# A routed expert layer with room for every token under each expert: places and scatters block by block, one load per tile

## What was changed

The scratch array gets 2048 rows for each expert and 2944 rows for tiles that hold no token, 19328 rows of 544 bytes. The base row of an expert is then fixed, so a block's places need only the counts of the tiles up to this block. Logits, choice, count, places and scatters are made for each of the four blocks in turn. Where an expert's tiles begin among the 23, and so the row of each tile, is computed at the end; SyncE loads 23 registers and issues one load for each tile, at most six in flight. The clearing of the array, now about 10.5 MB, is issued at the start of the recurrence, and not after it. Two of the eight weight splits go from the last stage into the recurrence's last steps. Matmuls that stood between the logits only to keep TensorE busy are gone; the 44 of `KEPT` are as they were.

```diff
@@ -76,7 +76,8 @@
...
 F_ROW = 2 * F0
-X1_LOADS = (0, 1, 3, 7, 12, 17, NT1)
+CAP = (TOKENS + P - 1) // P * P
+XS_ROWS = E1 * CAP + NT1 * P
...
@@ -291,10 +292,10 @@
...
         ID = D
-        PADS = NT1
+        PADS = XS_ROWS // P
         xs_words = xs.rearrange("p t n -> p (t n)")
-        blank = xs_words[:, 0:ID]
-        pad_ids = xs_words[:, ID:ID + PADS * (XR - ID)].bitcast(I32).rearrange("p (u n) -> p u n", u=PADS)
+        blank = xs_words[:, 0:XR]
+        pad_ids = xs_words[:, XR:XR + 2 * PADS].bitcast(I32).rearrange("p (u n) -> p u n", u=PADS)
...
@@ -1379,8 +1381,17 @@
...
                 sp.dma_start(f_raw[:, half, :], f_in[half].rearrange("e p n -> p e n")).then_inc(sg("f_in"), 16)
+            sp.wait_ge(sg("numbers"), NUMBERS + 2)
+            rows = xs_dram.rearrange("(u p) n -> p u n", p=P)
+            sp.dma_start(rows, blank.rearrange("p (u n) -> p u n", u=1).broadcast_to([P, PADS, XR])
+                         ).then_inc(sg("xs_clear"), 16)
+            sp.wait_ge(sg("xs_clear"), 16)
+            sp.dma_start(rows[:, :, ID:ID + 2].bitcast(I32), pad_ids).then_inc(sg("xs_clear"), 16)
         def rec_pool(pool):
+            pool.wait_ge(sg("routed"), NBLK + 1)
+            pool.memset(blank, 0.0).then_inc(sg("numbers"), 1)
+            pool.iota(pad_ids, [[P, PADS], [0, 2]], base=TOKENS, channel_multiplier=1).then_inc(sg("numbers"), 1)
             normed(pool, "ln3", 1)
...
@@ -1418,7 +1429,8 @@
...
-        LOW_FIRST, LOW_AHEAD = 1, 7
+        LOW_FIRST = 3
+        LOW_BEHIND = {0: (3,), 1: (4, 5), 2: (6, 7), 3: ()}
...
@@ -1578,9 +1590,11 @@
...
                                    ).then_inc(sg("f_high"), 1)
-                if isinstance(t, int) and t == SEQ + 1:
                     act.wait_ge(sg("f_in"), 32)
                     f_high(act, 0)
+                if isinstance(t, int) and t == SEQ + 1:
+                    f_high(act, 1)
+                    f_high(act, 2)
                 if isinstance(t, int) and t in (SEQ + 2, SEQ + 3):
...
@@ -1677,8 +1691,10 @@
...
                     store_low(1, n1 - 1, v)
-                if isinstance(t, int) and t == SEQ + 2:
+                if isinstance(t, int) and t == SEQ:
                     dve.tensor_tensor(centre1, ident, mean_mat[:, :], ALU.subtract).then_inc(sg("centre1"), 1)
+                if isinstance(t, int) and t in (SEQ + 1, SEQ + 2):
+                    f_low(dve, t - SEQ - 1)
                 if isinstance(t, int) and t in (SEQ + 3, SEQ + 4):
...
@@ -1705,27 +1721,32 @@
...
-        ROWS1_BANK = (5, 6, 2, 3)
-        PREFIX1, EXPERT1 = bank[4], bank[0]
+        ROWS1_BANK = FC_BANK
+        COUNT_BANK = (7, 4, 5, 6)
+        LOGITS1 = [bank[b][0:SEQ, 0:QUARTER * E1] for b in COUNT_BANK]
+        PREFIX1 = [bank[b][0:SEQ, 2 * QUARTER * E1:(3 * QUARTER + (b == COUNT_BANK[-1])) * E1] for b in COUNT_BANK]
+        EXPERT1 = bank[7]
         EW1 = TILES * E1
...
         TURN_AHEAD1, DOWN_LAG1 = 2, 2
-        x1_load = [next(g for g in range(len(X1_LOADS) - 1) if i < X1_LOADS[g + 1]) for i in range(NT1)]
+        def fetched1(i):
+            return 16 * (W_FETCHES[i % EARLY] + 2 + i // EARLY)
         def last_sp(sp):
-            sp.wait_ge(sg("numbers"), NUMBERS + 2)
...
+            sp.wait_ge(sg("route_dve"), AFTER["expert1"])
+            row_of = [nc.values_load(expert1_at[0:1, 2, i:i + 1], engines=(mybir.EngineType.SP,), min_val=0,
+                                     max_val=XS_ROWS - P,
+                                     skip_runtime_bounds_check_because="rows of an expert's tiles, or of the rest's")
+                      for i in range(NT1)]
             sp.wait_ge(sg("x1_out"), 16 * TILES)
-            for g in range(len(X1_LOADS) - 1):
-                i, n = X1_LOADS[g], X1_LOADS[g + 1] - X1_LOADS[g]
-                sp.dma_start(xs[:, i:i + n, :], xs_dram[i * P:(i + n) * P, :].rearrange("(u p) n -> p u n", p=P)
-                             ).then_inc(sg(f"fetched{g}"), 16)
+            for i in range(NT1):
+                if i >= EARLY:
+                    sp.wait_ge(sg(f"fetched{i % EARLY}"), fetched1(i - EARLY))
+                sp.dma_start(xs[:, i, :], xs_dram[bass.ds(row_of[i], P), :]).then_inc(sg(f"fetched{i % EARLY}"), 16)
             sp.wait_ge(sg("y1_out"), 16 * NT1)
...
@@ -1738,17 +1759,14 @@
...
             pool.wait_ge(sg("centred"), NORM["ln4"] + NBLK)
-            pool.memset(blank, 0.0).then_inc(sg("numbers"), 1)
-            pool.iota(pad_ids, [[P, PADS], [0, XR - ID]], base=TOKENS, channel_multiplier=1
-                      ).then_inc(sg("numbers"), 1)
             pool.iota(xrow[:, :, ID:XR].bitcast(I32), [[SEQ, TILES], [0, XR - ID]], base=0, channel_multiplier=1
...
             pool.wait_ge(sg("numbers"), NUMBERS + 4)
-            pool.wait_ge(sg("route_dve"), AFTER["slot"])
             for t in range(TILES):
                 if t % QUARTER == 0:
+                    pool.wait_ge(sg("route_dve"), AFTER["slot"] + 2 * (t // QUARTER))
                     pool.wait_ge(sg("x16_low"), NBLK + t // QUARTER + 1)
...
@@ -1777,38 +1795,45 @@
...
             pe.wait_ge(sg("fg_in"), 48)
-            for t in range(TILES):
...
+            def logits_of(j):
+                normed(pe, "ln4", j + 1)
+                for u in range(QUARTER):
+                    t = j * QUARTER + u
+                    mm = pe.matmul(LOGITS1[j][:, u * E1:(u + 1) * E1], xn[:, t * SEQ:(t + 1) * SEQ], fg_w,
+                                   start=True, stop=True, skip_group_check=True)
+                mm.then_inc(sg("f_logits"), 1)
             def rows_of(j):
...
-            rows_of(0)
...
+            def prefix_of(j):
+                pe.wait_ge(sg("route_dve"), AFTER["taken1"] + 2 * j)
+                tiles = QUARTER + (j == NBLK - 1)
+                first, out = j * QUARTER, PREFIX1[j]
+                pe.matmul(out, const16[0:SEQ, K_BEFORE:K_BEFORE + SEQ], taken1[:, first * E1:(first + tiles) * E1],
+                          start=True, stop=False, skip_group_check=True)
+                for t in range(first + tiles - 1):
+                    to = max(t + 1 - first, 0)
+                    mm = pe.matmul(out[:, to * E1:tiles * E1], const16[0:SEQ, K_ALL:K_ALL + SEQ],
+                                   taken1[:, t * E1:(t + 1) * E1].rearrange("p (z e) -> p z e", z=1).broadcast_to(
+                                       [SEQ, tiles - to, E1]), start=False, stop=t == first + tiles - 2,
+                                   skip_group_check=True)
+                mm.then_inc(sg("route_pe"), 1)
+            for j in range(NBLK):
+                logits_of(j)
+                rows_of(j)
+                prefix_of(j)
             pe.wait_ge(sg("route_dve"), AFTER["expert1_f"])
-            for a in range(2):
+            for a in range(3):
                 mm = pe.transpose(EXPERT1[0:1, a * SEQ:(a + 1) * SEQ], expert1_f[:, 1 + a:2 + a], ident[0:SEQ, 0:SEQ])
...
             def turn(i):
-                pe.wait_ge(sg(f"fetched{x1_load[i]}"), 16 * (W_FETCHES[x1_load[i]] + 2))
+                pe.wait_ge(sg(f"fetched{i % EARLY}"), fetched1(i))
                 if i >= 2:
...
@@ -1950,7 +1975,7 @@
...
             first_halves()
-            f_low(dve, 0)
+            f_low(dve, LOW_FIRST - 1)
             dve.wait_ge(sg("deviation"), STAGES["ln4"])
...
@@ -1970,49 +1995,62 @@
...
-            for e in range(LOW_FIRST, LOW_AHEAD):
-                f_low(dve, e)
             taken_tiles = taken1[:, 0:EW1].rearrange("p (t e) -> p t e", t=TILES)
-            dve.wait_ge(sg("f_logits"), 1)
+            dve.tensor_scalar(row_base, const[0:SEQ, C_PRI:C_PRI + E1], -float(CAP), float(E1 * CAP), ALU.mult, ALU.add)
+            def across(v):
+                return v.rearrange("p (z e) -> p z e", z=1).broadcast_to([SEQ, QUARTER, E1])
+            def along(v):
+                return v.rearrange("p (t z) -> p t z", z=1).broadcast_to([SEQ, QUARTER, E1])
+            def choose(j):
+                ts = slice(j * QUARTER, (j + 1) * QUARTER)
+                dve.wait_ge(sg("f_logits"), j + 1)
+                link(dve, dve.tensor_tensor(logit[:, ts], LOGITS1[j].rearrange("p (t e) -> p t e", t=QUARTER),
+                                            across(fg_b), ALU.add))
+                link(dve, dve.tensor_reduce(best[:, 0, ts], logit[:, ts], AX, ALU.max))
+                link(dve, dve.tensor_tensor(chosen[:, ts], logit[:, ts], along(best[:, 0, ts]), ALU.is_equal))
+                link(dve, dve.tensor_tensor(chosen[:, ts], chosen[:, ts], across(const[0:SEQ, C_PRI:C_PRI + E1]), ALU.mult))
+                link(dve, dve.tensor_reduce(best[:, 1, ts], chosen[:, ts], AX, ALU.max))
+                dve.tensor_tensor(taken_tiles[:, ts], chosen[:, ts], along(best[:, 1, ts]), ALU.is_equal
+                                  ).then_inc(sg("route_dve"), 1)
+            def slots(j):
+                ts = slice(j * QUARTER, (j + 1) * QUARTER)
+                dve.wait_ge(sg("route_pe"), AFTER["prefix1"] + j)
```

(45 more changed lines are left out.)

## The program it belongs to

```python
h = h + recurrence(layernorm(h))
xf = layernorm(h)                       # 2016 tokens, 128 values each
logits = xf @ Wg + bg                   # 8 experts
idx = argmax(logits, axis=-1)
for e in range(8):
    y = relu(xf @ W1[e] + b1[e]) @ W2[e] + b2[e]
    out = where((idx == e)[:, None], y, out)
h = h + out
```

## The kernel as it stood

| What | Value |
|---|---|
| time, median of 3 runs | 1059.58 us (1054.39 to 1059.93) |
| the profiled execution: its time / its span | 1058.06 us / 1056.2 us |
| TensorE busy / VectorE busy / ScalarE busy / GpSimd busy | 861.4 / 754.2 / 519.5 / 360.3 us |
| mean granted TensorE clock | 0.915 |
| 970 to 985 us: TensorE busy, VectorE busy, granted clock | 5.83 us, 8.50 us, 0.60 |
| 985 to 1000 us: TensorE busy, VectorE busy, granted clock | 11.34 us, 0.00 us, 0.72 |
| 1000 to 1020 us: TensorE busy, ScalarE busy, granted clock | 15.64 us, 14.83 us, 0.91 |
| TensorE's transposes of the 23 tiles waited for tile loads | 4.2 us, in 5 times |

### One profiled run, no edit

The page is one execution under the profiler, slowest core; times in us unless marked ns, Lnnn a source line. Parts: engine busy times, 40 slices in busy tenths (PEclk is TensorE's granted clock), DMA queues, the critical chain, the costliest instruction groups (busy, mean ns, idle before and its releaser), DMA issues.

```text
span 1056.2 us, 44652 instructions
## 1 busy us (share of the span) xinstructions
PE 861.4 (82%) x17239; PEld 681.1 (64%) x17239; DVE 754.2 (71%) x3032; ACT 519.5 (49%) x1605; POOL 360.3 (34%) x565
## 2 busy tenths in 40 slices
PE   4667777538778878786689999999999999998485
PEld 2346553414555555554389999999999999985253
DVE  4448986797655556555788888888888888877143
ACT  0446666505544545454445555555555555545082
POOL 0315764575555655663011111111111111100653
PEclk9778998558999999999799999999999999999686
DMA  7600004121122222222600000000000000002222
GB/s 251 265 17 1 1 1 158 59 65 38 41 66 68 65 67 65 66 44 61 207 5 2 0 0 0 0 0 0 0 0 0 0 0 0 0 2 61 59 78 104
DMA packets 30137, 50.64 MB, mean 48 GB/s; under 512 B 7969, under 2 KB 19161, under 8 KB 30074
## 3 DMA queue, kind: packets, MB, share of 16 engines
q1 hardware_dynamic: 23578, 36.95, 10.7%
q0 software_dynamic: 6496, 12.84, 4.5%
HBM read 38.40 MB, written 11.38 MB: 47 GB/s over the span
## 4 chain that ended last, share of the span: by engine, by line
PE 41%; issue 4%; DVE 3%; ACT 1%; DMA 1%; SPq 0%; POOL 0%; DVEq 0%; POOLq 0%; ACTq 0%
PE quad L1456 19%; PE bank L1456 16%; PE quad L1471 1%; PE bank L1471 1%; PE quad L1848 1%; PE quad L1845 1%; DVE post L1616 1%; DVE post L1655 0%; ACT post L1567 0%; PE bank L1815 0%; DVE post L1624 0%; PE bank L1444 0%; DVE post L1630 0%; DVE post L1644 0%; DMA post<-x_scratch 0%
## 5 line engine op out<-in xcount | busy, mean ns | idle before, releaser
L1456 PE MATMUL quad<-post,area 128*128 128x32 f16 (+1 forms) x7520 | 236.8, 182 | 3.2 <-DVE post L1661 2.1
L1456 PEld LDWEIGHTS quad<-post,area 128*128 128x128 f16 x7520 | 216.7, 96 | 17.4 <-DVE post L1661 9.3
L1456 PE MATMUL bank<-post,area 128*128 128x32 f16 (+1 forms) x6260 | 192.7, 180 | 5.3 <-DVE post L1661 3.7
L1456 PEld LDWEIGHTS bank<-post,area 128*128 128x128 f16 x6260 | 175.5, 96 | 18.2 <-DVE post L1661 4.3
L1409 POOL COPY post<-post 128x32 f32 (+1 forms) x126 | 28.8, 228 | 340.7 <-DVE post L1661 340.7
L1553 ACT ACTIVATE post<-post 128x96 f32<-128x96 f32 x252 | 71.4, 283 | 130.3 <-DVE post L1616 130.3
L885 POOL DMA_INDIRECT y_scratch<-area x78 | 77.1, 988 | 84.0 <-DVE area L1272 73.8
L1616 DVE TENSOR_REDUCE post<-quad 128x96 f32<-128x192 f32 x378 | 99.8, 264 | 2.9 <-PE quad L1456 2.6
L1616 DVE TENSOR_REDUCE post<-bank 128x96 f32<-128x192 f32 x378 | 99.3, 263 | 2.4 <-PE bank L1456 1.2
L974 PE MATMUL quad<-w0s,area 128*128 x312 | 60.4, 274 | 47.3 <-DVE area L1272 47.3
L1567 ACT ACTIVATE post<-post 128x32 f32<-128x32 f32 x252 | 57.8, 229 | 64.7 <-DVE post L1630 64.7
(11 more groups left out here) (328 smaller groups left out, 1808.1 us busy)
## 6 DMA issues: line engine op xcount, KB each, us to landing
w0s<-in_w SPq DMA_DIRECT2D x12, 768.0 KB
area<-in_rec SPq DMA_DIRECT2D x7, 640.0 KB
post<-y_scratch SPq DMA_DIRECT2D x8, 504.0 KB
area<-in_w SPq DMA_DIRECT2D x4, 768.0 KB
area<-in_f SPq DMA_DIRECT2D x2, 1024.0 KB, 7.5
area<-in_patches SPq DMA_DIRECT2D x1, 1488.4 KB
x_scratch<-post SPq DMA_DIRECT2D x1, 1472.0 KB, 7.2
area<-in_taps SPq DMA_DIRECT2D x1, 1350.0 KB
```

The source lines that it names most:

```text
L1456: mm = pe.matmul(at[0][:, at[1] + out.start:at[1] + out.stop], rec_w[:, w, s, m * P:(m + 1) * P], operand, start=False, stop=False, skip_g ...
```

## On the chip

The kernel now needs 2.9% more time.

The changed kernel took 1089.01 us (median of 10 runs, 1086.01 to 1094.86) against 1058.96 us before (median of 10 runs, 1053.66 to 1062.56). The ratio is 1.0291, with a 95% interval of 1.0264 to 1.0318: 2.9% slower. The profiled execution has a span of 1089.1 us, 32.9 us more than the 1056.2 us of before.

What follows compares the result with a forecast made beforehand. The bound was the chain of choice, places, sixteen scatters and tile loads; 7 us gained there was nearly all given back behind offsets, registers and idle matmuls, leaving 1.5 to 2 us: 1058 us, range 1052.5 to 1063.5 us.

Steps and rivals of the forecast that it cites:

- The clearing of 10.5 MB goes under the recurrence, whose DMA queues are idle, and costs nothing: At the recurrence: clearing the scratch array was to be hidden there and add no time.
- Scatters that start near 3 us behind the last normalizing multiply and end 7 us earlier: GpSimd behind the recurrence: sixteen scatters start near 971 us and end near 992 us, 7 us earlier than before.
- About 21 us of VectorE from the multiply until the tiles' offsets are there: VectorE after 967.6 us: small steps, weight splits and waits take about 21 us, so offsets come near 989 us.
- Some 2 us for 23 register loads: Between the tiles' offsets and the idle matmuls: loading 23 registers was guessed at some 2 us.
- The 44 idle matmuls come last and give back what the scatters gain: TensorE ahead of the first tile: idle matmuls end near 1003 us, giving back nearly all of the 7 us.
- TensorE doesn't wait for loads in its first tiles, 1.5 to 2 us less: First expert tiles: all tiles already lie in SBUF, so TensorE's load waits go, saving 1.5 to 2 us.
- The strongest way to a slower kernel: Behind the recurrence: VectorE needs 25 us, register loads 4 us, TensorE starts at 1009 us; about 1065 us in all.

## Afterwards

### Why the prediction was wrong

The prediction was that the change makes the kernel neither faster nor slower (1058 us, at most 1063.5 us). It took 1089.01 us against 1058.96 us. The main cause is the clearing of the large scratch array under the recurrence, which was put at nothing and made the recurrence 22.8 us longer; behind the recurrence another 10.5 us were lost, most of it to register loads that had been put at 2 us. Step by step:

- **"The clearing of 10.5 MB goes under the recurrence, whose DMA queues are idle, and costs nothing": wrong, and the main cause of the slowdown.** The recurrence was judged by its queues alone. Its matmuls took 452.4 us and not 429.6 us, 22.8 us of the 32.9 us by which the span grew. With nothing but the two transfers added to the kernel before, the same stretch took 453.8 us. It is two costs. The 10.5 MB of zeros alone, sent at the recurrence's start, made it 12.7 us longer; at step 40 of its 126 the same zeros moved at 281 GB/s beside undisturbed steps (109 VectorE operations in 20 us, against 109 and 110 in the kernel before). The 19328 numbers of 8 bytes alone, sent at step 40, made it 11.1 us longer, though they are 0.15 MB.
- What sets the first steps apart is the code on its way: in the changed kernel 9 instruction packets moved between 530 and 570 us, beside 18225 packets of the clears, and from 600 to 900 us none. In the slow steps TensorE stood four times for 1.4 to 2.4 us, 8.3 us in all, with nothing to wait for, and in the same steps of the kernel before not once. Each of the four ends 1.2 to 1.5 us behind the end of an instruction packet of 16 KB, one packet to each. Nine such packets move around the recurrence's start. The last of them had moved 38.0 us behind the first matmul in the kernel before and 50.5 us behind it with the zeros alone: 12.5 us later, beside a recurrence 12.7 us longer. By these times TensorE waited for its code; no run takes the fetch away to test it. The Trainium skill ("Runtime: NRT & Kernel Launch", Instruction fetch mechanics) says that each sequencer fetches its instructions in blocks of 16 KiB through a DMA queue of its own, and that the cost of it is mostly hidden. The trace agrees on one of its two instruction queues, whose packets are of 16 KB (5 of them made 0.08 MB); those of the other are of 8 KB. The fetch was hidden in the kernel before, which had no such stand, and was not with zeros on the same DMA engines.
- Why tiny pieces slow the engines at a time when no code moves stays open. With the numbers alone VectorE stood three times, 5.0 us in all, for a semaphore whose setter the trace doesn't name, and the granted clock fell to 0.50 for 10 us; what share each of the two has isn't shown. The Trainium skill ("DMA: Bandwidth & Descriptors", Specifications) says that transfers of pieces under 512 bytes are read, modified and written; no run here shows whether that happens. The pieces moved at 6 GB/s against 281 GB/s for pieces of 544 bytes, but as many pieces took about 27 us against about 42 us, so the low rate is mostly their size, and the standing engines don't follow from it.
- **Scatters that start near 3 us behind the last normalizing multiply and end 7 us earlier: right at the start, and too much at the end.** The first started 3.7 us behind it. The last ended 26.7 us behind it instead of 31.2 us, 4.5 us sooner; GpSimd had stood 3.1 us for the last block's places, which the sum had put at zero.
- **About 21 us of VectorE from the multiply until the tiles' offsets are there: 25.2 us** (990.2 to 1015.4 us). The steps took what they should, 0.19 us each. One wait was mis-sized: 4.4 us for the last block's count, whose matmuls end by the trace 3.8 us before VectorE goes on. TensorE's granted clock was 0.50 from 995 us on, and its ends are modelled, so what filled these 3.8 us is open. In two of four executions with this same code ahead of the offsets it took 22.6 and 22.8 us, so the miss is 1.6 to 4.2 us, by the execution.
- **Some 2 us for 23 register loads, called a guess: 8.5 us, 0.37 us each, the largest miss behind the recurrence.** With the registers loaded one at a time the idle matmuls started 0.1 us behind the offsets and the first tile came 8.4 us sooner. SyncE loads 23 registers too and issued its first tile load 8.0 us behind the offsets. The guess could have been a reading: the trace of the kernel before has TensorE's 23 loads from 979.4 us to 988.0 us, 0.30 us for the median one and 0.35 to 0.5 us from start to start. They were hidden there, just ahead of GpSimd's mark for the idle matmuls at 988.6 us, and count as no engine's busy time, so none of the rows read for the prediction shows them.
- **The 44 idle matmuls come last and give back what the scatters gain: right in mechanism.** They took 11.5 us and ended at 1035.4 us. Without them the first tile came 10.7 us behind the offsets instead of 19.9 us, held by its load alone, and that load by SyncE's register loads. With the two terms above, 4.2 us and 6.5 us too small, the stretch behind the recurrence grew by 10.5 us, where less than 1 us had been expected.
- **TensorE doesn't wait for loads in its first tiles, 1.5 to 2 us less: the waits went, the time didn't.** They fell from 4.2 to 0.7 us, but from the first transpose to the end it took 53.8 us against 54.0 us. TensorE's waits for VectorE's low halves rose from 4.4 to 5.9 us: another wait took the place of some of the first.
- The strongest way to a slower kernel was seen in the right place, behind the recurrence: VectorE with 25 us and registers with 4 us, 1065 us in all. The first came so, the second was twice that; the larger loss was in a stretch that the prediction had ruled out in one sentence.

### What to carry to other kernels

Idle DMA engines are not free room: when a transfer moves under another stage, ask whether that stage is just fetching code, and how many pieces the transfer has, not how many bytes. Here 10.5 MB in pieces of 544 bytes cost nothing that shows beside a running loop and 12.7 us beside its first steps, and 0.15 MB in pieces of 8 bytes cost 11 us beside the running loop. When a chain is shortened, list everything in program order behind its last result: register loads and idle matmuls that were hidden behind the old chain become the new end, and have to be moved or cut with it. Ask the trace for register loads by their line, since no busy time counts them.

### What the runs showed of the hardware

- While 10.5 MB of zeros moved at 281 GB/s, TensorE entering new code stood four times for 1.7 to 2.3 us, each time until 1.4 to 1.5 us behind the end of a 16 KB instruction packet; the stretch took 12.7 us longer. The same zeros beside the same loop at step 40, with no instruction packets, left VectorE's 109 operations in 20 us as they were.
- 19328 pieces of 8 bytes, 0.15 MB, occupied the DMA engines for about 27 us (6 GB/s), and a loop without DMA packets of its own (none from 600 to 900 us in the kernel before) took 11.1 us longer by its matmuls. The cause is open.
- 23 registers loaded from SBUF in a row took 8.5 us on TensorE and 7.7 us on SyncE, 0.37 and 0.34 us each. Spread over the loop, one ahead of each tile, they cost about 1.4 us in all, by one execution of each kernel.
- A lower granted clock at the start of the tiles (0.87 in the first 20 us without the idle matmuls, 1.00 behind them) made no difference that stands out in the time from the first tile to the end: 54.1 us and 53.8 us, where another execution of the same tiles took 53.1 us.
